# Input loads moved between queues, unread bf16 products between TensorE's work, and new merge tables, in a fused eight-layer block

**Profile.** How to read it: one execution, slowest core, us unless ns; L and a number is a source line. 1 busy time by engine, 2 the same in 40 slices (tenths; PEclk the granted TensorE clock), 3 DMA queues, 4 the chain that set the end, 5 groups by cost and what they waited for, 6 DMA issues and landing times.

```text
span 1103.9 us, 17553 instructions
## 1 busy us (share of the span) xinstructions
PE 880.6 (80%) x6939; PEld 596.4 (54%) x6943; DVE 650.8 (59%) x1662; ACT 467.8 (42%) x734; POOL 189.3 (17%) x281
## 2 busy tenths in 40 slices
PE   2176798888879998998697578987889999989622
PEld 1054587765754466544474557775665454447411
DVE  4867755343254356577876878446245345357697
ACT  1032344645434454365342246345544644344211
POOL 2521221113220030000112014113310310000100
PEclk8556699998889987899785599999999999999755
DMA  7700000000000000000000000000000000000000
GB/s 214 257 1 10 1 11 2 1 2 3 1 1 2 1 10 1 0 1 10 10 1 1 1 10 2 2 1 1 2 1 1 1 1 1 0 1 1 1 0 19
DMA packets 10450, 16.25 MB, mean 15 GB/s; under 512 B 2849, under 2 KB 7778, under 8 KB 9858
## 3 DMA queue, kind: packets, MB, share of 16 engines
q0 software_dynamic: 2224, 10.04, 2.5%
q1 hardware_dynamic: 8146, 5.11, 1.8%
HBM read 14.09 MB, written 1.05 MB: 14 GB/s over the span
## 4 chain that ended last, share of the span: by engine, by line
PE 61%; DVE 19%; ACT 9%; issue 5%; POOL 4%; DMA 1%; SPq 1%; POOLq 0%; DVEq 0%; ACTq 0%
PE bank L1773 9%; PE bank L1784 9%; PE bank L1477 8%; PE bank L1642 4%; PE bank L1515 3%; PE bank L1469 3%; PE bank L1655 3%; PE bank L1779 2%; PE bank L1501 2%; PE bank L1685 2%; PE bank L1637 2%; ACT pT L588 2%; PE bank L1585 2%; PE bank L1669 2%; POOL rstd L475 2%
## 5 line engine op out<-in xcount | busy, mean ns | idle before, releaser
L1341 DVE TENSOR_TENSOR pT<-bank,e 128x512 f32<-128x512 f32 x128 | 88.2, 689 | 109.2 <-PE bank L1779 98.0
L749 ACT ACTIVATE e<-bank,bu 128x512 f32<-128x512 f32 x128 | 87.2, 688 | 125.1 <-PE bank L1773 123.7
L1773 PE MATMUL bank<-xnT,wu 128*128 128x512 f32 x256 | 134.9, 610 | 0.0
L1784 PE MATMUL bank<-pT,wd 128*128 128x512 f32 x256 | 132.1, 597 | 0.5 <-ACT e L735 0.5
L1477 PEld LDWEIGHTS bank<-vals,pT 128*128 128x128 f32 x768 | 106.9, 222 | 27.7 <-ACT pT L588 16.4
L1477 PE MATMUL bank<-vals,pT 128*128 128x36 f32 x768 | 109.0, 304 | 15.1 <-ACT pT L588 13.6
L668 ACT ACTIVATE arena<-bank 128x512 f32<-128x512 f32 x96 | 56.8, 598 | 92.7 <-PE bank L1642 47.0
L472 POOL TENSOR_SCALAR ve<-mv 128x4 f32<-128x4 f32 x32 | 8.7, 272 | 477.4 <-DVE mv L859 476.7
L588 ACT ACTIVATE pT<-bank 128x512 f32<-128x512 f32 x104 | 58.2, 598 | 63.5 <-PE bank L1469 62.3
L1469 PE MATMUL bank<-ident,e 128*128 128x128 f32 x384 | 64.5, 316 | 24.8 <-ACT e L614 19.1
L1773 PEld LDWEIGHTS bank<-xnT,wu 128*128 128x128 f32 x256 | 47.7, 194 | 52.0 <-issue 50.2
(11 more groups left out here) (301 smaller groups left out, 1640.6 us busy)
## 6 DMA issues: line engine op xcount, KB each, us to landing
wu<-in_wu POOLq DMA_DIRECT2D x1, 1984.0 KB, 9.0
wd<-in_wd POOLq DMA_DIRECT2D x1, 1984.0 KB, 12.1
ctxT<-in_ctxT SPq DMA_DIRECT2D x4, 256.0 KB, 3.1
x<-in_x SPq DMA_DIRECT2D x4, 256.0 KB, 5.2
mask<-in_mask SPq DMA_DIRECT2D x8, 128.0 KB, 3.4
w1f<-in_w1f POOLq DMA_DIRECT2D x1, 1024.0 KB, 5.5
w2f<-in_w2f POOLq DMA_DIRECT2D x1, 1024.0 KB, 7.5
out<-x SPq DMA_DIRECT2D x4, 256.0 KB, 2.3
```

The costliest lines, as they stand in the source:

```text
L749: act.activation(u.hb[:, e % 4, :], c.bank(f"up{e}")[:, :], ACT.Gelu, bias=bu2[:, e:e + 1]).then_inc(c.takes(f"up{e}"), 1)
L1341: v.tensor_tensor(u.hg[:, e % 4, :], c.bank(use)[:, :], u.hb[:, e % 4, :], ALU.mult).then_inc(c.takes(use), 1)
L1773: mm(c.bank(use)[:, :], wu2[:, e, :], u.xnT[:, :], start=True, stop=True).then_inc(c.fills(use), 1)
L1784: mm(c.bank("acc")[:, :], wd2[:, e, :], u.hg[:, e % 4, :], start=e == 0, stop=False).then_inc(c.sem("down"), 1)
```

**Starting point.**

| | us |
|---|---|
| time before, median of 3 runs (1106.93 to 1110.02) | 1108.62 |
| the profiled execution's own time | 1105.79 |
| its span in the trace | 1103.9 |
| TensorE busy with matmuls (share of the span) | 880.6 (80%) |
| VectorE busy | 650.8 (59%) |
| ScalarE busy | 467.8 (42%) |
| GpSimd busy | 189.3 (17%) |

**Task.**

```python
x = x + jnp.tanh(g_xattn[0]) * _L0_xattn_ref(_layernorm(x), ctx, ctx, mask, bias, ...)  # 16 heads of 8, q k v clamped, softmax
x = x + jnp.tanh(g_ffn[0])   * _L0_ffn_ref(_layernorm(x), ...)   # 8 experts, each takes its top 16 tokens
x = x + jnp.tanh(g_xattn[1]) * _L1_xattn_ref(_layernorm(x), ctx, ctx, ...)   # 16 heads of 64, causal softmax
x = x + jnp.tanh(g_ffn[1])   * _L1_ffn_ref(_layernorm(x), rhs)   # int8 quantised product
x = x + jnp.tanh(g_xattn[2]) * _L2_xattn_ref(_layernorm(x), ctx, mask, ...)  # squared relu in place of softmax
x = x + jnp.tanh(g_ffn[2])   * _L2_ffn_ref(_layernorm(x), ...)   # 31 experts and a shared one, gelu
x = x + jnp.tanh(g_xattn[3]) * _L3_xattn_ref(_layernorm(x), ctx, ctx, ...)   # 16 heads of 8, softmax
x = x + jnp.tanh(g_ffn[3])   * _L3_ffn_ref(_layernorm(x), ...)   # fp4 block quantised gate, up and down
```

**Modification.**

- The weights' loads leave GpSimd's stream and stand on SyncE's queue, at its start, before the second turn's activations. The small constants, biases and gates are issued by ScalarE's queue. x of slot 0 is now the first load.
- The single wait for all eight constants is split (`ident_in`, `b0_in`, `g_in`, `const_in`, `halves`), and VectorE prepares the constants after slot 0's first norm instead of ahead of all its work.
- The scaling of q by 8^-0.5 and its clamp share an instruction's place in a0, kx takes the scaled head mask instead, and the two masked copies of a0's tile are one of double size.
- The strings of ORDER are new for all four engines. TensorE's now has 539 letters a to h among its 1,987 characters: each one issues a bf16 product, 128x128 by 128x512, from constants into one of the eight banks, after a wait that all that was put in this bank is emptied. Nobody reads the product. By blocks of 112 characters the letters are 5, 36, 22, 51, 0, 23, 3, 46, 65, 62, 26, 28, 24, 0, 0, 11, 76, 61.

```diff
     def fills(self, use):
-        return self.slot.fill[BANK_OF[self.name, use]]
+        b = BANK_OF[self.name, use]
+        self.slot.filled[b] += 1
+        return self.slot.fill[b]
...
-def weave(streams, order):
+def weave(streams, order, between=None):
     for c in order:
-        next(streams[int(c)], None)
+        if c.isdigit():
+            next(streams[int(c)], None)
+        else:
+            between(ord(c) - ord("a"))
...
+            load_x(U[0], 0)
             load_ctx(U[0], 0)
             for i, n in ((1, "k"), (2, "v"), (0, "q")):
                 sp.dma_start(w0[:, i, :], A[f"w0{n}"]).then_inc(S0["w0_in"], 16)
-            load_x(U[0], 0)
...
-            sp.dma_start(g_raw[:, 4:8], A["g_ffn"].unsqueeze(0).to_broadcast([128, 4])).then_inc(S0["const_in"], 16)
...
+            sp.dma_start(w1f0[:, :, :], A["w1f0"]).then_inc(S0["w0f_in"], 16)
+            sp.dma_start(w2f0[:, :, :, :], A["w2f0"]).then_inc(S0["w0f_in"], 16)
...
+            sp.dma_start(wu2[:, 0:31, :], A["wu2"]).then_inc(S0["w2f_in"], 16)
+            sp.dma_start(wd2[:, 0:31, :], A["wd2"]).then_inc(S0["w2f_in"], 16)
...
@@ gpsimd
+            g.memset(mhalf[:, :], -0.5).then_inc(S0["halves"], 1)
...
             def weights(u, c):
                 yield
-                pool.dma_start(cw[:, :], A["cw"]).then_inc(S0["w0f_in"], 16)
-                yield
-                pool.dma_start(w1f0[:, :, :], A["w1f0"]).then_inc(S0["w0f_in"], 16)
...
-            pool.wait_ge(S0["consts"], 1)
+            pool.wait_ge(S0["halves"], 1)
...
@@ scalar
+            for dst, src in ((ident, A["ident"]), (hmask, A["hmask"])):
+                act.dma_start(dst[:, :], src).then_inc(S0["ident_in"], 16)
+            act.dma_start(b0[:, 0:1], A["b0q"].unsqueeze(1)).then_inc(S0["b0_in"], 16)
...
@@ vector
-            dve.wait_ge(S0["const_in"], 16 * 8)
-            dve0(v.tensor_copy(ident_bf[:, :], ident[:, :]))
...
             def a0(u, c):
                 d = u.d
                 yield from norm(u, c, 0.0)
+                if u.index == 0 and c.turn == 0:
+                    yield
+                    constants_ready()
...
-                yield from clamp(u, u.qr, u.qc, 9.6)
-                d(v.copy_predicated(u.qc[0], u.qc[2].bitcast(I32), u.qr))
-                yield
-                d.wait()
-                v.tensor_scalar(u.qs, u.qc[0], RS8, None, ALU.mult).then_inc(c.sem("qs"), 1)
+                yield from clamp(u, u.qr, (u.qs, u.qc[1], u.qc[2]), 9.6)
+                v.copy_predicated(u.qs, u.qc[2].bitcast(I32), u.qr).then_inc(c.sem("qs"), 1)
...
-                    for b in range(2):
-                        d(v.copy_predicated(of_batch(e, b), u.mask0[:, t, b, :].unsqueeze(1).to_broadcast([128, 8, S]),
-                                            neg[:, 0:1].unsqueeze(2).to_broadcast([128, 8, S])))
+                    d(v.copy_predicated(e.rearrange("p (h n) -> p h n", n=2 * S),
+                                        u.mask0[:, t, :, :].rearrange("p b k -> p (b k)").unsqueeze(1).to_broadcast([128, 8, 2 * S]),
+                                        neg[:, 0:1].unsqueeze(2).to_broadcast([128, 8, 2 * S])))
...
@@ tensor
             def a0(u, c):
                 if c.turn == 0:
                     yield
-                    pe.wait_ge(S0["w0_in"], 16 * 6)
-                    pe.wait_ge(S0["const_in"], 16 * 8)
+                    pe.wait_ge(S0["w0_in"], 16 * 3)
...
-            weave([stream(u, programs) for u in U], ORDER["pe"])
+            def keep_warm(n):
+
+                u, b = U[n // 4], n % 4
+                pe.wait_ge(u.free[b], u.filled[b])
+                mm(u.bank[b][:, :], ident_bf[:, :], causal_bf[:, :].unsqueeze(1).to_broadcast([128, 8, S]), start=True, stop=True)
+
+            weave([stream(u, programs) for u in U], ORDER["pe"], keep_warm)
```

More of the change, by code:

```diff
@@ L70 @@
     "pool":
-        "1111000000011111111111111111111110000111111000000111100000011111100011111100000001100000000010100000011111111111"
-        "1111000000111111100000011111100000000001111110000001111101000001100110111111011111100000000000011000010000001111"
-        "1111111111111111111000000111111000000111111",
+        "0000000110000111111000000111100000011111100011111101100000010000000100011111100000011111111000000111111110000001"
+        "1111100000000111111000000001111101000001100111111110011111100000000000011000010000001111111111111111111111100000"
@@ L74 @@
+        "0111111000000111111",
     "act":
[L75 to L82, removed]
-    "dve":
[L84 to L94, removed]
@@ L95 @@
-    "pe":
[L96 to L108, removed]
@@ new lines @@
+        "0001100000100000001000000001001011101011111001111001011110101111000000001000000000000000101000000000000110000110"
+        "0001100001000001100000001111001100111111111111111100000000000011111111100001110001111111111111011110001111111111"
+        "1000000111110000011110111000001111000011100111100000110011110010000000000000000000000000000111101011110010111110"
+        "0000000100000010000001110010011011111111101101101101111111101001111111110010101101111011111111111111111100000100"
+        "0000000000000110110011100000010100100000000101000010000000001000011110111110000000100111100001001111100000000000"
@@ new lines @@
+        "0100001000000000110000110001110000110001111111111111111101111100011111001111000011111011000011110000001111100001"
+        "1110111111111110111111111111011110000111000000101110001010111101111010101111010111101000100001011101000110111111"
+        "111011111111111111111110110010110010000100001100001111111111000000111111110000111101001010110001110011",
+    "dve":
+        "0000111111101000010101010101010111111100010101010001010101111111111101011100010101010101000101010111111110101111"
+        "1110100011111100100110111011111111110101000000000000101001111111111111101101110100001111110000111111001010010111"
+        "1111110000100111110001110100111110100001010101000010100000011111100010000001111000111110100101101110001100000000"
+        "0000000000000000000000000000000000000110010000001110000011100000111001110010001000000011111110110111111100100010"
+        "1010100000010000100010010111011010100001000001001001010100111010100000100001001001010011111111000111011000011010"
+        "1100101111011011111110000010100000011001110000100010000010101111010111111111100001001001011111111101110101011010"
+        "0000000001010101111111111111101011100001101111111010101111111111101010000101111111111111111101110100111110101111"
+        "1111111101100101100101111100010000001010100000111101101000111100011000000111100001011000000000000000011110011011"
+        "1011001111100110000001110011100111001110011110010101111101111011111010101111111101111111111111111111100000101100"
+        "1111100000111000000011111000001111100000001111111111111100110011000011110000010101010101010101010101010111110010"
+        "10101010101010101010101010101010101100010101010101010101010101010101011101",
@@ new lines @@
+    "pe":
+        "000000000011000001000000010000000000101110000011111011100000101110d11010111aa000111001110c1100111000110000e01110"
+        "100000ccc000fcc000001100111010010hccccccccccccccccc00000h1hcc010011100110010100100110001ggggggcc0100111010111111"
+        "01110111110110010000010110ggg1111100000g1011011aaaa111aaaaa11a110c111cccc0000111c1100000cc1011000001100001111100"
+        "10000100000111110100100bbbbbb00bb00bbbbbaaaaaaa1aaaa1111aaa00b000bbbb00011b1b11bbbaaaaa1aaaaaa0aa11111000d000000"
+        "0000000000000000000000000000000000000000000000000000000000000000000000000000000000000000000000000000000000000000"
+        "01111000a001100001111aaaa1111100000cc010011ddd011000ffcc1100110000e00011111000f1100001a0aaaa001aa000110111111111"
+        "1111b11111111111111111111111011111000111111110011111111011111111111101111a11111111111111110111100000111011111a11"
+        "11111111111111111aaaa111aa11aaaa11110aaaaaaaa0011a1a1100a1a011aaaaaa00c000cccc01111dddddddd111111ccccc1111110011"
+        "1101cccc11000eec1110010000ffcc000ccaaa000aaaa00aaaaaaa000aaaaa001aaaa111aa000d1d011dddbbb1bbbbbbbbbbbbbbbbbb00b0"
+        "0b0bbbb0ddddddddddddddddddd1dddd011111d1dddddddd0dd0a0000a00ccaaa010aa1100011000010011111cc000100cccc000hhhhhhcc"
+        "00000110010000111cccc111111000001101011100110cccc1110110011110000ff000fffffcc01111100100h1c0001hhhg00100000gge11"
+        "1011101100000111c01111011a11a11a1aaaa111aaaa1111101100001111ccccccccc00c000ccc0ggg111110000011100001100110000100"
+        "11000011111bb001110011001110011a11a111aaaaa100000bbb1011100111aaaaaa10aaaaa00000000000d0000000100001111000000000"
+        "0111110001000000011111001110010000000011111000010000111110000100001100000011000000110011000000000001111010001000"
+        "1100000000000001000011100011111111111111111111111111111110001111001111111111111111111111111111111111111111111111"
+        "11111111111111111111111111110001111111111000011100110d111001ddddddd011111d0001c001100001111000111111000a11111100"
```

(120 more changed lines are left out.)

19 lines of the change are left out of this document (removed).

**After the run.** The kernel now needs 3.4% less time.

The kernel after took 1070.63 us (median of 4 runs, 1065.95 to 1075.27) where the kernel before, beside it, took 1107.78 us (4 runs, 1106.72 to 1110.02): a ratio of 0.9662, 95% interval 0.9617 to 0.9707, so 37.2 us less. The profiled execution of after is the fastest of its four, 1065.95 us with a span of 1064.2 us; its mean granted clock was 0.960, and 0.953, 0.930 and 0.932 in the other three. Before, the profiled one had 0.859. Readings from this one trace are thus some 5 us too kind to the change.

A forecast was written before the change was run, and what follows sets the result against it. TensorE was taken to bound most of the kernel, except its head and stretches where both slots sit in small VectorE steps. Sum: 1108.6 - 11 (head) - 30 (clock) + 13 (products) = about 1081 us, range 1052 to 1112 us.

The forecast's parts named there:

- The head: Kernel start: chain waits of 6.76 us (small constants) and 4.56 us (GpSimd writing weights' descriptors) both go, -11 us.
- The clock's return: Some 220 us at clock 0.6 to 0.8: TensorE's busy time about 60 us shorter at full clock, half regained, -30 us.
- The products' cost: TensorE's 539 unread products at 388 ns, 209 us against 223 us idle, not all in true gaps: +13 us.
- The new merge tables: The new order of all four engines' steps, left at zero.
- the way to the other side: On TensorE, 60 us of products fall on the chain, clock returns only 15: about 1143 us; slower overall given 0.14.

**Why the prediction was right.**

Before any of it was measured I forecast 1081 us (1052 to 1112), 28 us less than before, as three terms: 11 us from the head, 30 us from TensorE's clock, and 13 us paid for the unread products. It took 1070.63 us, 37.2 us less. The direction, the range and the mechanisms held. Each of the three terms was too small. The errors of the last two have opposite signs and largely cancel, and that part of the closeness is luck.

The main cause of the gain is the clock that the unread products hold up. With them left out and all else as it is, the kernel took 1094.55 us with a granted clock of 0.857, against 1070.63 us with 0.93 to 0.96: 24 of the 37 us, where the forecast had 30 - 13 = 17. The rest is the head: the new loads, split waits and shorter clamps and mask copies, with the merge tables of before and no products, took 1090.57 us beside 1107.59, 17 us less. The two don't add up to 37 but to 41, because the new tables without products took 4 us more than the old (1094.55 and 1090.57 us, within the intervals).

**The head, forecast -11 us, measured -17.** The mechanism is as read: the chain waited 6.76 us for the last small constant and 4.56 us ahead of a GpSimd step, which I put down to the weights' loads that GpSimd issues just before, and both waits are gone. I had taken their sum. The second was larger than its piece on the chain, and a third was left out. GpSimd's first step on the scores could have started at 44.43 us, when the first maxima were there, and started at 54.45: 10.0 us, and with the loads moved away 0.1 us. The chain shows only 4.56 of it, since it counts from the last thing VectorE finished. VectorE's maxima came 9.5 us earlier, not 6.76: a third wait on the chain, 6.61 us ahead of GpSimd's maximum over the weights, had VectorE idle for 3.37 us and was in no term. That VectorE would then be dense held: it was busy for 51.6 of the first 60 us with the loads alone, where it was for 36.5 before. The first exp of slot 0 starts at 36.9 us in place of 56.4, and a lead of 16 to 18 us is kept to the end.

**The clock's return, forecast 30 us, by the busy times 54.** I took TensorE's busy time in the slow stretches to be 60 us shorter at full clock, and half of that as regained. In the trace with the products TensorE's other work keeps it busy for 834.8 us in place of 889.0 without them, 54 us less. So the 60 was near, though read from too little: I had put the slow stretches at 220 us with a clock of 0.6 to 0.8, while the mean of 0.859 over 1103.9 us makes 311 us at the lower of the two levels (an estimate from these two numbers), and after, with 0.960 over 1064.2 us, it is 85 us. Halving it was what missed. That it is the streamed columns that do this, and not the waits, the places or the weight loads, is shown by the same 539 products 8 columns wide: 1094.93 us and a clock of 0.856, as with none. The Trainium skill, "TensorE: Matmul & The Clock Gate", section "What's actually happening", says that the slow clock is the default and that activity releases it; this pair of runs agrees, with 0.93 to 0.96 for the wide products and 0.856 for the narrow ones.

**The products' cost, forecast 13 us, by the busy times 26.** I priced them at 388 ns each, 209 us in all, and supposed that nearly all would land in idle time. They take 140.0 us, since in a row one starts before the other has ended, and they add 107.5 us to TensorE's busy time (834.8 to 942.3 us); its idle time fell from 203.9 us without them to 121.9, by 82 us, which leaves 26 as paid for. On the chain of waits they stand for 45 us. Neither number is the cost by itself, but both are above 13. That no large reserve of idle time was left is measured: doubling each product at the same clock cost 86 us more for 111.6 us of added busy time.

**The new merge tables, forecast 0.** By themselves they bring nothing that can be told. With the products they matter: the 539 products put ahead of the same steps in the old merges gave 1128.36 us where the new tables gave 1070.63. This is the way to the other side that the forecast named, products with real work behind them, at about 1143 us. 35 of the 46 us by which its trace is longer than that of the same tables without products had built up by the last expert product, and two clumps of 50 and 57 products that stood on the chain behind it made the last stretch 12 us longer.

**Where the time came back.** With products against without, the lead is 2.4 us at the end of the first attention, 3.9 us at the first expert product of f2, 15 us at the end of the first turn (501.7 and 516.8 us), 24.4 us at the last expert product and 28.8 us at the end. The stretch from the last of the other residual sums to the last one of f3, where the chain is mostly VectorE's quantising, took 62.5 us with them, 64.2 without and 62.7 before, although 128 of the 539 products run between 1000 and 1050 us. What they brought there is 1.7 us.

**What to carry to other kernels.**

A low granted clock is something to look for in a kernel whose TensorE idles often and briefly, and filling the idle time with wide unread products can pay: 24 us of 1095 here. But it depends on how many there are and where they stand: the same products gain 24 us, half of them about a third of that, twice as many lose 86 us against the single set, and in an order that they weren't placed for they lose 38. Leave them out once and look at what they are worth. Look first, though, for the waits at the head: one semaphore for eight constants, and loads issued by an engine that also computes, held back 17 us that nothing later returned or used up. And size such a wait from when the waiting step had its inputs to when it started, since the chain can show less: 4.56 us there were 10.0 here.

**What the hardware showed beyond that.**

**The clock at the head differs between executions of the same instructions.** No product runs before 98 us, and up to there the kernels with and without products issue the same work. Yet in the first 60 us the granted clock was 1.00 in the trace of after and 0.68 in that without products; with each product doubled it was 1.00, with narrow ones it fell to 0.58 between 15 and 30 us. One window of each, without products and with doubled ones:

```profile
0.00:60.00 60.00, 28.67 (x157) 20.71 (x157) 54.39 (x135) 13.63 (x20) 10.18 (x16) 0.68 0.65 217
```

```profile
0.00:60.00 60.00, 31.06 (x157) 22.03 (x157) 54.13 (x135) 13.64 (x20) 10.01 (x16) 1.00 0.65 217
```

It is worth up to the 2.4 us between the two ends of the first attention (82.0 and 79.6 us; doubled 79.6, narrow 81.6), which thus aren't the products' doing. The first exp stands at 34.6 us in either. Why one execution keeps the clock there and another doesn't, no run here shows.

**A narrow product is not free.** 8 columns take 166 ns (median) where 512 take 379: a sixty-fourth of the columns, but 44% of the time of one. Placed among other matmuls much of that overlaps: 539 of them are busy for 35.9 us and add 13.4 us to TensorE's busy time, and the clock stays as without them.
